# Larger image groups for the expert layers (2, 4, four times 6, 2 instead of 2, seven times 4, 2) in a fused patch, retention and expert block

### What does this kernel compute?

```python
h = concatenate([patches(x) @ W_embed + b_embed + pos_embed, txt], axis=1)   # (32, 324, 256)
h = h + retention(layernorm(h))          # q, k, decay mask, group norm, gate, W2
z = layernorm(h)
probs = softmax(einsum('ntd,ed->nte', z, gate_w))
g, m = top_k(probs.transpose(0, 2, 1), 81)            # 81 rows per expert and image
xin = z[batch_idx, m]
hid = gelu(einsum('nekd,edf->nekf', xin, w1), approximate=False)   # 256 -> 1024
hid = einsum('nekf,efd->nekd', hid, w2)                            # 1024 -> 256
h = h + zeros.at[batch_idx, m].add(g[..., None] * hid)
```

### What does the change do?

The 32 images are grouped as 2, 4, 6, 6, 6, 6, 2 instead of 2, 4, 4, 4, 4, 4, 4, 4, 2. `G`, the largest group, becomes 6, and with it the widest product has 6 x 81 = 486 columns; there are 7 groups, so 56 instead of 72 pairs of group and expert. Several arrays lose their own room in SBUF: the gathered rows `xg` lie in `xe` (partitions 0 to 80, whereas the image rows of `xe` use partitions 96 to 127); the scaled rows `y` of the later groups lie in two of the weight preparation's buffers, those of group 0 in a small array `y0`; and two of the four preparation buffers now lie in the part of `h1` that the first group, with its 162 columns, leaves free. The rows of 486 columns are four chunks of up to 128, which take two halves of two PSUM banks.

```diff
--- before.py
+++ after.py
@@ -46,7 +46,7 @@
 FO = FF // P
 CAP = 2 * S // NE
 PAD = CAP + 1
-SIZES = (2, 4, 4, 4, 4, 4, 4, 4, 2)
+SIZES = (2, 4, 6, 6, 6, 6, 2)
 NG = len(SIZES)
 G = max(SIZES)
 FIRST = tuple(sum(SIZES[:g]) for g in range(NG + 1))
@@ -384,6 +384,11 @@
 
         xt = sb("xt", [P, SIDE, WPIX])
         xe = sb("xe", [P, SIDE, WPIX])
+
+
+
+        xg = xe[:, :, :].rearrange("p a w -> p (a w)").bitcast(F16)[:, 0:2 * G * 2 * D]\
+            .rearrange("p (e s d) -> p e s d", e=2, s=G)
         h = sb("h", [P, 2, 3, D])
         h2 = sb("h2", [P, 2, 3, D])
         st = sb("st", [P, 3, 6])
@@ -438,21 +443,26 @@
         slot = sb("slot", [P, 2, NE, NC, 2])
         slout = sb("slout", [P, 2, NE, NC], U32)
         gs = sb("gs", [P, 2, NE, NC])
-        y = sb("y", [P, 2, NC, D])
-
-        xg = sb("xg", [P, 2, G, 2 * D], F16)
+        y0 = sb("y0", [P, 2, len(chunks(0)), D])
+
         xin = sb("xin", [P, 2, DH, 2, SL], F16)
         wr = sb("wr", [P, 2, 2, 2, WH], F16)
         yT = sb("yT", [P, DH, SL])
         h1f = sb("h1f", [P, 2, 2, SL])
         h1 = sb("h1", [P, 2, 2, FO, SL], F16)
-        raw3 = sb("raw3", [P, 3, WH])
+        raw2 = sb("raw2", [P, 2, WH])
+        y = raw2[:, :, :].rearrange("p a b -> p (a b)")[:, 0:2 * NC * D].rearrange("p (e c d) -> p e c d", e=2, c=NC)
 
 
 
         holes = h1[:, :, :, :, :].rearrange("p e k f n -> p e (k f n)").bitcast(F32)
-        raw = [raw3[:, k, :].rearrange("p (a b) -> p a b", a=2) for k in range(3)]
-        raw.append(holes[:, :, FO * SL // 2:FO * SL // 2 + WH // 2])
+        own = FO * SIZES[0] * CAP
+        raw = [raw2[:, k, :].rearrange("p (a b) -> p a b", a=2) for k in range(2)]
+        raw += [holes[:, k, own:own + WH].rearrange("p (a b) -> p a b", a=2) for k in range(2)]
+
+        def rows_of(e):
+
+            return y0[:, e % 2, :, :] if e < NE else y[:, e % 2, :, :]
 
         def half_of(n, k):
 
@@ -893,7 +903,7 @@
                 def turn_back(e):
                     pe.wait_ge(c_yT, e + 1)
                     for c, (k0, n) in enumerate(chunks(group_of(e))):
-                        bank, o = (2, D * c) if c < 2 else (3, 0)
+                        bank, o = 2 + c // 2, D * (c % 2)
                         for dh in range(DH):
                             last = pe.transpose(pf[0:n, bank, o + P * dh:o + P * (dh + 1)], yT[:, dh, k0:k0 + n],
                                                 ident)
@@ -1030,8 +1040,8 @@
                     if e >= 2:
                         act.wait_ge(d_scat, 16 * pieces(e - 1))
                     for c, (k0, n) in enumerate(chunks(group_of(e))):
-                        bank, o = (2, D * c) if c < 2 else (3, 0)
-                        act.activation(y[0:n, e % 2, c, :], pf[0:n, bank, o:o + D], ACT.Copy,
+                        bank, o = 2 + c // 2, D * (c % 2)
+                        act.activation(rows_of(e)[0:n, c, :], pf[0:n, bank, o:o + D], ACT.Copy,
                                        scale=gs[0:n, group_of(e) % 2, e % NE, c:c + 1]).then_inc(c_y, 1)
 
                 load_attention_weights()
@@ -1500,7 +1510,7 @@
                     for c, (k0, n) in enumerate(chunks(g)):
                         pool.indirect_dma_start(
                             out=out_rows, out_offset=bass.IndirectOffsetOnAxis(ap=slout[0:n, g % 2, e % NE, c:c + 1], axis=0),
-                            in_=y[0:n, e % 2, c, :], in_offset=None, compute_op=ALU.add).then_inc(d_scat, 16)
+                            in_=rows_of(e)[0:n, c, :], in_offset=None, compute_op=ALU.add).then_inc(d_scat, 16)
 
                 pool.memset(slot[:, :, :, :, :], 0.0).then_inc(c_slot0, 1)
                 for step in steps:
```

### What did one profiled run look like?

How to read it: one execution, slowest core, us unless ns; L and a number is a source line. 1 busy time by engine, 2 the same in 40 slices (tenths; PEclk the granted TensorE clock), 3 DMA queues, 4 the chain that set the end, 5 groups by cost and what they waited for, 6 DMA issues and landing times. The chain is left out here.

```text
span 1938.6 us, 38484 instructions
## 1 busy us (share of the span) xinstructions
PE 1709.4 (88%) x15238; PEld 1319.7 (68%) x15238; DVE 1330.1 (69%) x3307; ACT 803.9 (41%) x1518; POOL 764.7 (39%) x598
## 2 busy tenths in 40 slices
PE   4877777679999999999999999999999999899886
PEld 2554666567776777777767777777776777566675
DVE  3677888977687667876687667867787557754432
ACT  0221434333443344444444444344443445355554
POOL 0101313134441654236433644256423543465454
PEclk9998988879999999999999999999999999899998
DMA  9966687759775887778775887688877875456575
GB/s 130 200 145 105 113 194 171 158 107 197 157 162 132 185 174 151 159 159 162 170 154 117 167 173 163 142 157 182 173 141 151 153 166 154 105 164 170 158 234 134
DMA packets 215470, 304.65 MB, mean 157 GB/s; under 512 B 60642, under 2 KB 189882, under 8 KB 196858
## 3 DMA queue, kind: packets, MB, share of 16 engines
q1 hardware_dynamic: 139186, 123.86, 38.3%
q10 hardware_dynamic: 20552, 135.65, 20.6%
q0 software_dynamic: 55552, 42.68, 14.0%
HBM read 242.52 MB, written 59.41 MB: 156 GB/s over the span
## 5 line engine op out<-in xcount | busy, mean ns | idle before, releaser
L865 PE MATMUL pf<-xin,wr 128*128 128x324 f16 (+1 forms) x3456 | 496.2, 289 | 48.1 <-ACT h1f L1006 43.4
L1501 POOL DMA_INDIRECT out_dram<-y,slout x200 | 349.0, 1745 | 477.5 <-ACT y L1034 343.6
L887 PE MATMUL pf<-h,wr 128*128 128x324 f16 (+1 forms) x3456 | 463.7, 289 | 0.0
L1006 ACT ACTIVATE h1f<-pf,wsc 128x324 f32<-128x324 f32 (+1 forms) x576 | 280.1, 498 | 416.9 <-PE pf L865 383.7
L865 PEld LDWEIGHTS pf<-xin,wr 128*128 128x128 f16 x3456 | 315.3, 99 | 176.1 <-ACT h1f L1006 47.9
L1346 DVE SCALAR_TENSOR_TENSOR h<-h1f,wsc,h 128x648 f16<-128x648 f32 (+1 forms) x288 | 259.4, 904 | 199.9 <-ACT h L1014 195.8
L887 PEld LDWEIGHTS pf<-h,wr 128*128 128x128 f16 x3456 | 314.9, 99 | 108.9 <-issue 3.3
L1486 POOL DMA_INDIRECT xg<-x_split,idx x256 | 280.1, 1094 | 249.9 <-DVE idx L1318 146.9
L658 PE MATMUL pa<-we,xt 128*98 128x256 f32 x768 | 175.9, 386 | 0.0
L1014 ACT ACTIVATE h<-h1f,wsc 128x648 f16<-128x648 f32 (+1 forms) x216 | 167.4, 775 | 7.0
L658 PEld LDWEIGHTS pa<-we,xt 128*98 128x98 f32 x768 | 166.1, 245 | 2.4
(11 more groups left out here) (148 smaller groups left out, 2325.6 us busy)
## 6 DMA issues: line engine op xcount, KB each, us to landing
wr<-w_split ACTq DMA_DIRECT2D x128, 1024.0 KB, 6.9
xt<-in_x_dram SPq DMA_DIRECT2D x160, 196.0 KB, 6.5
xt<-in_x_dram SPq DMA_DIRECT2D x96, 189.0 KB, 11.6
w_split<-wr SPq DMA_DIRECT2D x16, 1024.0 KB, 5.3
raw<-in_L_ffn_w_dram SPq DMA_DIRECT2D x24, 512.0 KB, 7.8
xe<-in_x_dram SPq DMA_DIRECT2D x32, 196.0 KB, 9.1
out_dram<-h SPq DMA_DIRECT2D x32, 196.0 KB
x_split<-xhl SPq DMA_DIRECT2D x32, 196.0 KB
```

What stands on the lines that cost most here:

```text
L865: last = pe.matmul(pf[:, m % 2, 0:n], wr[:, e % 2, 0, wp, o:o + P], xin[:, e % 2, hf, xp, 0:n], start=k == 0, stop=k == 5)
L887: last = pe.matmul(pf[:, 2 + dh, 0:n], wr[:, e % 2, 1, wp, o:o + P], hidden(e)[:, hp, f, :], start=k == 0, stop=k == 3 * FO - 1)
L1006: act.activation(h1f[:, m // 2 % 2, m % 2, 0:n], pf[:, m % 2, 0:n], ACT.Gelu, scale=wsc[:, e % NE, 0:1])\
L1501: pool.indirect_dma_start(out=out_rows, out_offset=bass.IndirectOffsetOnAxis(ap=slout[0:n, g % 2, e % NE, c:c + 1], axis=0), in_=y[0:n, e ...
```

### How long did it take before?

| | before |
|---|---|
| median time | 1936.94 us (1932.8 to 1940.5, 3 runs) |
| the profiled execution's own time | 1940.43 us |
| its span | 1938.6 us, mean granted clock 0.966 |
| PE busy | 1709.4 us (88%) |
| PE weight loads busy | 1319.7 us (68%) |
| DVE busy | 1330.1 us (69%) |
| ACT busy | 803.9 us (41%) |
| POOL busy | 764.7 us (39%) |
| bytes moved by DMA | 304.65 MB, mean 157 GB/s |

### Did it help?

The edit cost 0.55% of the run time.

| | before | after |
|---|---|---|
| median time | 1939.33 us (8 runs) | 1950.15 us (1945.36 to 1957.13, 8 runs) |
| ratio | 1 | 1.0055, 95% interval 1.0035 to 1.0075 |
| span of the profiled execution | 1938.6 us | 1947.9 us |
| PE busy | 1709.4 us | 1704.0 us |
| PE idle (span less busy) | 229.2 us | 243.9 us |

The changed kernel is slower, by about half a per cent. Less of everything is done, but PE is busy only 5.4 us less and idle 14.7 us more; together that is the 9.3 us between the spans.

The account below looks back on a forecast made before the run. The prediction took TensorE to set the pace once weights are prepared, with PE busy about 95%. Its sum was 1937 - 36 (products) - 8 (turning back, selections, Gelu waits) + 9 (lag) = 1902 us, stated as 1905, range 1882 to 1936.

Parts of the forecast that it names:

- the saving from wider products: Expert products: 218 ns estimated for 486 columns, an image 27.9 instead of 29.4 us, 36 us over 24 images.
- the cost of the lag between groups: First six images' attention beside four images' experts, longer tail: about 69 us added, 60 returned, 9 us of cost.
- 36 + 8 us: Gains: 36 us in expert products; 8 us from fuller turning-back chunks, two selections fewer and shorter Gelu waits.
- The shorter waits for the Gelu: Expert stages: the Gelu's fixed part is shared by more columns; one part of the 8 us estimate.
- its strongest way to the other side: First six images keep 50 us each, only 30 us return, coarser steps delay attention: 1950 us; chance of slower 0.12.

### Why was the prediction wrong?

The forecast was 1905 us, 32 us faster than the 1937 known at that time; the kernel became 11 us slower (1950.15 against 1939.33, ratio 1.0055, 1.0035 to 1.0075). Three steps failed: a wait stood in no term of the sum, the saving from wider products was put too high, and the cost of the lag between groups too low.

**The main cause of the slower time, which the forecast's sum put at nothing: the router's exponentials came too late for three of the groups.** The schedule puts them behind a certain step of the experts (the second of an expert's first products), and otherwise right before the step that needs the probabilities. With groups of four, two experts pass per image of attention and such a step always came in time; with groups of six 1.33 pass, and in groups 2, 3 and 4 none did. PE then stood still for 4.9 us, while ScalarE made a copy for the same image (0.7 us) and three for the next one (0.5 us each), loaded the table for the exponentials (1.28 us) and evaluated them (0.32 us), and VectorE made probabilities of them; 14.7 us in all, a wait that before did not exist. With nothing changed but the step that triggers the exponentials, the ratio to before went from 1.0055 (1.0035 to 1.0075) to 0.9995 (0.9981 to 1.0009): these 0.6%, 11.6 us, are as much as the whole measured loss. This step explains why the kernel is slower than before; why it is only level with early exponentials, and not 32 us faster, lies in the other two. The Trainium skill's page "ScalarE: Activation LUTs", section "What ACT_TABLE_LOAD costs", states about 1283 ns for the load, and the trace agrees with 1.28 us; it adds a drain of about 1380 ns for a switch, of which this timeline shows nothing: the load begins about 0.02 us after the copy ahead of it ends, and the exponentials 0.01 us after the load.

**The saving in the products was mis-sized: 36 us forecast, about 9 us found.** The step was to take the busy time of products of 162 and 324 columns (88 and 153 ns), to read 65 ns per 162 columns and a fixed cost from them, and to let wide products share that cost. The estimate of 218 ns for 486 columns was near (221 measured by the same reading), but the reading counts the end of every run of products, which overlaps the next instruction (1.81 us of busy time below, where the next one starts after 1.65), and the stretches at lower clock in which the narrow ones run (a granted clock of 0.89 in the first 453.5 us, against 0.99 up to 1708.6). Taken from one start to the next, there is hardly a fixed cost to share. The timeline of the kernel before:

```profile
905.42 1.81 PE L887 MATMUL pf<-h,wr 128*128 128x324 f16 x12
907.07 1.81 PE L701 MATMUL pa<-x2T,aw 128*128 128x324 f16 x12
```

and after:

```profile
1092.71 2.63 PE L897 MATMUL pf<-h,wr 128*128 128x486 f16 x12
1095.17 1.40 PE L777 MATMUL pa<-gateT,x2T 128*128 128x8 f32 x12
```

Twelve products of 324 columns take 1.65 us to the next start, 137.5 ns each, and twelve of 486 take 2.46 us, 205 ns each: 0.42 ns a column either way. The Trainium skill's page "TensorE: Matmul & The Clock Gate", section "Back-to-back issue gap", gives N/2.4 + 2.5 ns for the isolated gap between matmuls of N columns at full clock; by that an estimate is 137.5 ns for 324 columns and 205 for 486, and this trace agrees. For a stream of weight loads and products, as here, the same section puts the spacing at large N below that gap, and this trace does not agree. Summed over the trace from start to next start, idle time left out, all the expert products took 902.9 us before and 893.6 after.

**Width did save something, about 0.7 us an image; the forecast had 1.8** (36 + 8 us over 24 images). With early exponentials, 12 images of attention beside the experts of 12 took 626.4 us in sixes, 52.2 an image; before it was 52.9. From start to next start, idle time left out, a product of 324 columns took 144.1 ns on average before and one of 486 took 212.1 with early exponentials, which is 27.7 and 27.1 us an image, and the turning back to rows fell from 46.5 to 41.0 us in all. Inside the runs the medians are 137 and 205 ns, which is 26.3 and 26.2 us an image, no saving; so what the products saved lies at the edges of runs or in the clock there. With 12 of the 24 images put back into fours, and the lag, tail and early exponentials kept, the ratio was 1.0056 (1.0037 to 1.0075) and not 0.9995, about 12 us; but of these only 8.6 lie where the widths differ, and 7.0 lie in the six images beside the experts of four, which came later there and had a lower clock (0.95 against 0.97); the other stretches were 3 us shorter.

**The shorter waits for the Gelu were seen rightly, but they paid nothing.** PE's waits for it before the first products fell from 43.4 to 19.2 us, while its waits in the attention's own chain rose as much: for three of VectorE's results, 27.4 us before and 55.4 after. PE's idle time outside the wait for the probabilities was 229.2 us before and 243.9 - 14.7 = 229.2 after.

**The lag was forecast at 9 us net; about 18 were found.** With early exponentials the first six images beside the experts of four took 274.7 us (forecast: 270), but the images before had taken 52.9 us each and not 55, which was a count of eight copies in 440 us; so 43 us came back and not 60. The tail grew by 61 us (291.0 against 230.0); the forecast wrote 69, where its own terms, 64 us of PE at a busy share of 44.85 in 50, make 71. Net that is 18 us, with the tail's own gain from width taken off already. A shorter tail did not help where it was bought with more lag in front: with groups of 2, 6, 6, 6, 6, 4 and 2 the tail was as short as before (229.8 us), but six images ran beside the experts of two, the start took 79.5 us more than with 2, 4, 6, 6, 6, 6 and 2, and the kernel still took 1.0045 of the time before (1.002 to 1.007).

**The arrays that were made to share room play no part.** With the grouping put back and the sharing kept, the ratio was 1.0013 (0.9994 to 1.0031).

**That the forecast had named 1950 us as its strongest way to the other side is luck.** By that way the first six images would keep 50 us each and coarser steps would hold up each attention by 1 us or more. They took 47.2 us each (283.0 / 6), and 45.8 with early exponentials; and with these an image of the middle took 52.2 us and not more than the 52.9 before.

So the sum that was 36 + 8 - 9 = 35 us of gain became, in the profiled executions: about 22 us gained in the stretch of 18 images beside the experts of 18 (915.9 us with early exponentials, where before the same stretch is 1255.1 - 6 x 52.9 = 937.7), 18 lost to the lag, and 12.6 lost to the late exponentials (11.6 by the ratios), together the 9.3 us between the spans. Of the 22, width at 0.7 us an image makes 13; the rest, in the last six images of that stretch, is not explained.

### What carries over to other kernels?

When a static schedule is regrouped, list every step that is placed by a rule ("behind the next step of this kind") and see whether such a step still comes before the deadline; a rule that always held with two experts an image can fail with one and a third, without any error. Take the price of a matmul from one start to the next inside a run, and never from the busy time of groups with different run lengths and clocks: a fixed cost read from those is not there to be saved. A larger group is a longer pipeline: what the first stage does without its partner must come back in the tail.

### What did the hardware show that was not expected?

At its place, a wait of 4.9 us for the router's probabilities held PE up by more than 4.9 us. In the 4 us behind the first of the three the granted clock was 0.58, and products of 324 columns ran at 270 ns each; with the exponentials issued earlier, so that the wait was gone, the clock at the same place was 1.00 and they ran at 138 ns, a ratio close to that of the two levels, 2.4 and 1.2 GHz. The six products lost about 0.8 us in this way and the instructions behind them about as much again: six transposes took 1.28 us to the next start and not 0.65, and the twelve products after those 1.45 and not 1.32. Behind each of the other two waits six products of 486 columns took 2.43 us to the next start, 405 ns each, against 205 elsewhere. The kernel as a whole got back less than this when the waits went, 11.6 us for three of them, since part of the time came back at later waits.
